# Causal mixture: the second expert's queries and keys projected on two column halves of the array in turn

## The diff under test

Slots 0 and 1 are projected as before. Slots 2 and 3, the 64 columns of queries and of keys of expert 1, now alternate chunk by chunk; the queries go to partitions 0 to 63 of PSUM and the keys to partitions 64 to 127, so that the two use different column halves of the array. The scores still read both on partitions 0 to 63, so ScalarE's second copy becomes two, and that of the keys moves them from partitions 64 to 127 down to 0 to 63.

```diff
                 def queries_and_keys(t):
                     if t >= 2:
                         pe.wait_ge(qk_ready.sem, qk_ready.after(t - 1))
-                    first = 0
-                    for slot, n in enumerate((2 * HD, 2 * HD, HD, HD)):
+                    at = lambda rows, slot: ps[rows, 3 + t % 2, slot * P:(slot + 1) * P]
+                    whole, lower, upper = slice(0, P), slice(0, HD), slice(HD, P)
+                    for group in (((whole, 0, 0, P),), ((whole, 1, P, P),), ((lower, 2, 2 * P, HD), (upper, 3, 2 * P + HD, HD))):
                         for c in range(NC):
                             r = C + 1 - c
-                            last = pe.matmul(ps[0:n, 3 + t % 2, slot * P:(slot + 1) * P], w["wqk"][0:r, c, first:first + n],
-                                             xt[0:r, c, t * P:(t + 1) * P], start=(c == 0), stop=(c == NC - 1))
-                        first += n
+                            for rows, slot, first, n in group:
+                                last = pe.matmul(at(rows, slot), w["wqk"][0:r, c, first:first + n], xt[0:r, c, t * P:(t + 1) * P],
+                                                 start=(c == 0), stop=(c == NC - 1))
                     last.then_inc(qk_in.sem, 1)
...
                     act.copy(QK[:, t % 3, 0:2, :], ps[:, 3 + t % 2, 0:2 * P])
-                    act.copy(QK[0:HD, t % 3, 2:4, :], ps[0:HD, 3 + t % 2, 2 * P:4 * P]).then_inc(qk_ready.sem, 1)
+                    act.copy(QK[0:HD, t % 3, 2, :], ps[0:HD, 3 + t % 2, 2 * P:3 * P])
+                    act.copy(QK[0:HD, t % 3, 3, :], ps[HD:P, 3 + t % 2, 3 * P:4 * P]).then_inc(qk_ready.sem, 1)
```

## What the kernel has to compute

```python
gate = softmax(relu(x @ Wg1 + bg1) @ Wg2 + bg2)      # two of three experts are kept per token
qk = x @ Wqk + bqk
q, k = qk[..., :C].reshape(.., E, HD), qk[..., C:].reshape(.., E, HD)
for e in range(E):
    qe, ke, ve = q[:, :, e], k[:, :, e], x @ Wv[e] + bv[e]
    if e == 0: qe = depthwise_conv3(qe) + conv_b
    att = einsum('btd,bsd->bts', qe, ke) / sqrt(HD)
    if e == 2: att = att + pos_bias[:T, :T]
    ys.append(masked_softmax(att, causal) @ ve)
out = (stack(ys) * gate_weights) @ Wp + bp
```

## Where the time went without the edit

| what | before |
|---|---|
| median of 3 runs | 1317.38 us (1315.42 to 1343.63) |
| the profiled execution: time / span of its slowest core | 1311.3 / 1309.2 us |
| TensorE matmuls, busy share of the span | 69% |
| VectorE | 62% |
| ScalarE | 32% |
| GpSimd | 21% |
| the queries and keys, line 1416: 256 matmul instructions | 38.4 us busy |

### One profiled run, no edit

One profiled execution on the slowest core, in us unless ns is written; L12 is line 12 of the kernel. 1 busy time (PEld: TensorE's weight loads), 2 busy tenths in 40 slices (PEclk: granted clock), 3 DMA queues, 4 the chain that ended last, 5 costly groups with the idle time before them and its releaser, 6 DMA issues. The chain is left out here.

```text
span 1309.2 us, 20063 instructions; the slowest of 8 cores (1289.7 to 1309.2 us)
## 1 busy us (share of the span) xinstructions
PE 904.1 (69%) x7468; PEld 747.4 (57%) x7468; DVE 817.6 (62%) x2138; ACT 413.4 (32%) x935; POOL 274.1 (21%) x287
## 2 busy tenths in 40 slices
PE   3167675472399926887788789997878888970028
PEld 1034444372399924666566479996856777950027
DVE  1663799865044325999579749983747973128973
ACT  1143675411122201333322155442316433221012
POOL 0011444422300045543200104430220220000000
PEclk9665886685599966989799699995869895985558
DMA  7206000014300074000000000000000007000000
GB/s 191 66 8 172 1 2 1 1 27 176 110 22 22 20 187 119 13 2 3 1 1 2 1 1 2 2 1 1 1 1 1 1 1 228 1 2 0 0 0 7
DMA packets 23063, 45.63 MB, mean 35 GB/s; under 512 B 7506, under 2 KB 18759, under 8 KB 22167
## 3 DMA queue, kind: packets, MB, share of 16 engines
q1 hardware_dynamic: 21432, 41.21, 11.3%
q0 software_dynamic: 1536, 3.15, 0.8%
HBM read 37.27 MB, written 7.08 MB: 34 GB/s over the span
## 5 line engine op out<-in xcount | busy, mean ns | idle before, releaser
L1992 DVE STREAM_TRANSPOSE a_probs_blocks<-a_scores 32x384 f32<-32x384 f32 x128 | 72.9, 569 | 9.0 <-POOL a_scores L1872 7.5
L635 PE MATMUL psum<-f_xt_slot,f_slot_w 97*128 97x128 f32 (+1 forms) x552 | 68.1, 281 | 0.0
L635 PEld LDWEIGHTS psum<-f_xt_slot,f_slot_w 97*128 97x128 f32 (+1 forms) x552 | 66.1, 197 | 0.5 <-ACT f_xt_slot L666 0.5
L802 PE MATMUL psum<-a_probs_t,a_values 128*32 128x128 f32 x48 | 3.0, 421 | 83.3 <-DVE a_probs_t L786 83.3
L1889 PE MATMUL psum<-a_w,a_xt 97*128 97x384 f32 (+3 forms) x128 | 48.4, 541 | 8.1 <-DVE a_probs_blocks L2026 8.0
L701 DVE TENSOR_TENSOR f_y<-psum,f0b_w 128x192 f32<-128x192 f32 x23 | 8.2, 358 | 67.8 <-PE psum L647 67.8
L802 PEld LDWEIGHTS psum<-a_probs_t,a_values 128*32 128x32 f32 x48 | 2.1, 165 | 84.0 <-issue 84.0
L647 PE MATMUL psum<-f_slot_w,f_hidden 128*128 128x192 f32 x276 | 48.5, 326 | 0.0
L881 DVE BATCH_NORM_STATS2 bn_stats<-residual 128x6 f32<-128x192 f32 x100 | 35.9, 360 | 17.4 <-POOL residual L1174 14.4
L1900 PE MATMUL psum<-identity,a_qn 128*128 128x128 f32 x96 | 18.9, 349 | 39.4 <-POOL a_qn L1862 39.4
L1889 PEld LDWEIGHTS psum<-a_w,a_xt 96*128 96x128 f32 (+1 forms) x128 | 29.8, 253 | 25.9 <-issue 21.3
(11 more groups left out here) (504 smaller groups left out, 2645.0 us busy)
## 6 DMA issues: line engine op xcount, KB each, us to landing
f0a_w<-in_f0a_w SPq DMA_DIRECT2D x1, 5376.0 KB, 24.9
f0b_w<-in_f0b_w SPq DMA_DIRECT2D x1, 5376.0 KB, 18.5
tok_x<-in_tok_x SPq DMA_DIRECT2D x4, 896.0 KB, 12.8
f_w<-in_f_w SPq DMA_DIRECT2D x1, 3584.0 KB
f2late_w<-in_f2late_w SPq DMA_DIRECT2D x1, 3072.0 KB, 11.3
routed_x<-zeros SPq DMA_DIRECT2D x1, 2208.0 KB, 8.4
routed_y<-f_y SPq DMA_DIRECT2D x23, 96.0 KB, 1.6
f_x_sorted<-routed_x SPq DMA_DIRECT2D x2, 768.0 KB, 8.2
```

The source lines that it names most:

```text
L635: last = pe.matmul(ps[:, 2 + 2 * (s % 2) + f // HALF, f % HALF * P:(f % HALF + 1) * P], w1s[0:r, s % RING, c, f * P:(f + 1) * P], XT[0:r, ...
L1992: last = dve.transpose(PT[out_rows, t % 2, :, rows], SC[rows, t % 3, :, 32 * c:32 * c + 32])
```

## A guess before measuring

The prediction took VectorE to bound the causal mixture's steady part, so 14 steady tiles bring about 0; with 1 us gained at the beginning, 1317.4 - 1 is about 1316 us, range 1309 to 1323 us.

## Timing with the edit

Change in run time: +1.0%.

Over 16 runs each, before took 1312.91 us and after 1323.15 us (medians). In some executions of either kernel one die runs at a lower clock and takes some per cent longer; the ratio leaves these out (three of before, one of after; medians of the others 1309.57 and 1323.01 us). The ratio after to before is 1.0104, 95% interval 1.0078 to 1.013: about 13.6 us slower. The profiled execution of after took 1323.29 us, with a span of 1321.2 us on core 2.

What follows compares the result with a forecast made beforehand.

Steps and rivals of the forecast that it cites:

- its strongest alternative: Steady causal-mixture tiles: new idleness lowers TensorE's clock, 1.5 us over VectorE in 13 tiles, about 1337 us; slower by over 2%: 0.03.
- VectorE's pace: Steady part of the causal mixture: VectorE, busy 18.48 of 20 us, sets 5.15 us per tile.
- would still be busy over 70% of each tile: Steady tiles after the change: TensorE's claimed busy share, the ground for holding a clock fall unlikely.
- The one row it had at 0.60 clock: Profile row cited for the clock risk: TensorE busy 14.46 of 22 us, granted clock 0.60.
- The price of 1337 us: Whole kernel if the clock falls: 3.7 us of TensorE work grow to about 6.7 us per tile, in 13 tiles.
- The freed work: TensorE's projections in each tile: four of 16 instruction slots go, about 0.5 us per tile.
- ScalarE's extra copy: Each tile: one more small copy, about 0.2 us, beside the path because its keys are used a tile later.
- The gain at the beginning: First two tiles' projections, before the first scores: at most 2 us saved, counted as 1 us.
- more of them at the low clock: Filler matmuls ahead of the first scores: running longer at the low clock, they lose part of the at most 2 us.

## Looking back

### Why the prediction was wrong

The prediction said 1316 us, no change beyond noise; measured were 1323.15 us against 1312.91, a ratio of 1.0104 (1.0078 to 1.013). That 1323.15 lies only just above the predicted range (1309 to 1323) is luck: the prediction started from 1317.4 us, the median of three runs, 4.5 us above that of 16.

**The main cause.** Pairing shortened TensorE's projections from 2.18 to 1.75 us per tile of 128 tokens, in a stage in which VectorE set the pace and TensorE already waited. With that much less to do, TensorE lost its clock: the granted clock fell from 1.00 to 0.50 (2.4 to 1.2 GHz) within the first few tiles and stayed there to the end of the projections on all eight cores. At half clock TensorE needs 6.83 us for a tile, more than VectorE's 5.15, and sets the pace itself; the stage grew from about 100.6 to about 117.6 us. Shown by giving the work back: with one useless unpaired projection more per tile, and everything else of the change kept, the clock stayed at 1.00, a tile took 5.14 us and the kernel 0.9983 of before (0.9953 to 1.0014). Whether the clock goes by the amount of work or by the length of the waits is not shown, since each run changed both together.

**The step that failed.** The prediction had this mechanism as its strongest alternative: if the new idleness let the clock fall, a tile would take about 6.7 us, 1.5 us over VectorE's pace, and the kernel 1337 us (measured: 6.83 us, 1.68 over, some 17 us more in the stage). It set it aside with the sentence that TensorE "would still be busy over 70% of each tile, so I hold that unlikely". This step failed. The one row it had at 0.60 clock, with TensorE busy 14.46 of 22 us, showed that the clock can fall here; no row showed that a loop with more waiting than the present one keeps it. The runs showed that it doesn't: with the useless projection in tiles 2 to 5 alone, the clock held there; in tile 7, on the slowest core, TensorE was busy 3.78 of 5.14 us, over 70% as forecast, and in tile 8 the clock fell from 1.00 to 0.50 and stayed there to the last projection. The price of 1337 us was too high, since it counted 13 slow tiles and started from 1317.4 us: the nine rounds from tile 6 to tile 15, 61.4 us instead of 45.4, make up 16 of the 17 us.

**What held.** The freed work: about 0.5 us per tile was forecast, 0.43 measured. VectorE's pace was right while the clock held: 5.15 us. ScalarE's extra copy lies beside the path, as forecast: with the copies and the new places kept, but no two halves next to each other, the kernel took 1.0012 of before (0.9973 to 1.0051). The gain at the beginning was forecast at 1 us: from the first projection to the first scores it is 658.39 - 645.86 = 12.53 us before and 652.23 - 640.35 = 11.88 us after, 0.65 us less on these two cores (as means over the eight cores, 12.82 and 11.66 us, 1.16 less). The two projections became 1.69 us shorter and the kernel's own filler matmuls behind them 1.04 us longer (5.84 instead of 4.80), more of them at the low clock, as the prediction had said.

**Why it does not recover.** A fall alone would not have cost much. With expert 1's queries and keys as one group of 128 columns, which frees a little more time without pairs (1.60 us per tile instead of 2.18), the clock fell and rose again and again, the tile stayed at 5.15 us, the stage took 89.0 us from the first scores on, against 87.9 before and 105.8 with pairs (means over the eight cores), and the time was 1.0022 of before (0.9989 to 1.0054). With 64-column groups it mostly stayed down, paired (6.83 us per tile) or, in a kernel with pairs in the first six tiles alone, unpaired (7.87 us), with TensorE busy 20.00 of 20 us by the profile; on two of that kernel's cores it rose again, early, and then held. So the loop has two lasting paces with the same instructions: cores of one and the same run went either way, with 99.6 and 124.7 us for the stage. Why the 128-column form got its clock back on all eight cores and the 64-column forms rarely do stays open.

The Trainium skill, "TensorE: Matmul & The Clock Gate", section "What's actually happening", says that "the default state is throttled, and activity releases the throttle". The trace agrees in so far as the clock fell when TensorE did less: 0.50 after it waited 1.16 instead of 0.72 us ahead of the scores. It does not agree with the release as far as the profile's busy share goes: 20.00 of 20 us busy, and still 0.50. What the default state is, no run here shows.

### What to carry to other kernels

Before you shorten TensorE's work in a stage where it already waits for another engine, look at its granted clock: work of TensorE that lies off the critical path may be what holds the clock up, and then making it faster makes the kernel slower. Where it must be shortened, check the granted clock in each stretch of the new trace before anything else; one useless group of matmuls per round, the size of what was freed, tells at once whether the clock is the cause. Give the work back from the start: given late, it did not bring the clock back here (7.87 us per tile). Work out the slack at both clock levels: here TensorE had 1.75 us of slack at 2.4 GHz and was 1.68 us short at 1.2 GHz.

### What was not expected of the hardware

- The clock fell although TensorE never stood idle longer than 1.16 us between the first scores and the fall, on all eight cores; before, with waits of 0.68 to 0.73 us in the first rounds and one of 1.03 or 1.04 us later, it did not.
- At 0.50 a loop can stay down for the rest of its projections, with TensorE busy 20.00 of 20 us in the profile. More work per tile, given late, lengthened the tile from 6.83 to 7.87 us and did not raise the clock.
- Two 64-column groups on the two column halves overlap, but not fully: 0.43 us is freed of the 2.18 / 4 = 0.55 us that four of 16 equal slots would be. One group of 128 columns frees 2.18 - 1.60 = 0.58 us with fewer instructions.
- With the 64-column groups set between the wide ones, the same 16 instructions take 2.52 us instead of 2.18.
